# A three-stage convolution, attention and factorisation kernel: per-bank waits and an earlier key-value matrix at the image boundary, Newton's intermediate in PSUM, and a copy moved to ScalarE

**Profile.** One profiled execution on the slowest core, in us unless ns is written; L12 is line 12 of the kernel. 1 busy time (PEld: TensorE's weight loads), 2 busy tenths in 40 slices (PEclk: granted clock), 3 DMA queues, 4 the chain that ended last, 5 costly groups with the idle time before them and its releaser, 6 DMA issues. The chain is left out here.

```text
span 5072.8 us, 71647 instructions
## 1 busy us (share of the span) xinstructions
PE 4762.8 (94%) x23730; PEld 2098.7 (41%) x23730; DVE 3603.9 (71%) x4840; ACT 3974.5 (78%) x4972; POOL 2513.1 (50%) x1767
## 2 busy tenths in 40 slices
PE   4999999869999999999999899999999999996899
PEld 2444444424444444444444344444444444442344
DVE  5888777756777777777777677777777777775554
ACT  2666666648888888888888788888888888885565
POOL 0222222245656655665665665665665566563332
PEclk8999999979999999999999999999999999998899
DMA  2111111033555545445455645455554544544332
GB/s 41 42 43 41 40 43 32 20 59 48 75 75 75 75 73 76 73 73 76 73 74 75 97 72 76 74 75 75 75 75 73 76 73 73 76 74 93 77 78 58
DMA packets 2194309, 338.62 MB, mean 67 GB/s; under 512 B 2176288, under 2 KB 2188864, under 8 KB 2188864
## 3 DMA queue, kind: packets, MB, share of 16 engines
q1 hardware_dynamic: 2192448, 318.47, 39.4%
q10 hardware_dynamic: 1792, 19.27, 1.4%
HBM read 49.74 MB, written 39.22 MB: 18 GB/s over the span
## 5 line engine op out<-in xcount | busy, mean ns | idle before, releaser
L1061 POOL TENSOR_TENSOR nu<-x,y 128x812 f32<-128x812 f32 x600 | 1156.0, 1927 | 1306.3 <-ACT y L1017 1305.6
L1135 DVE TENSOR_TENSOR h<-h,pu 128x406 f32<-128x406 f32 x1200 | 638.2, 573 | 473.1 <-PE pu L958 460.9
L953 PE MATMUL pr<-h,ma 128*64 128x406 f32 x4800 | 934.5, 507 | 39.1 <-DVE nu L1128 19.9
L953 PE MATMUL pu<-nu,mb 128*64 128x406 f32 x4800 | 950.9, 513 | 21.6 <-DVE h L1135 21.5
L958 PE MATMUL pu<-nu,mb 128*64 128x406 f32 x4800 | 950.9, 513 | 0.0
L1128 DVE SCALAR_TENSOR_TENSOR nu<-pr,nu 128x812 f32<-128x812 f32 x600 | 602.4, 1004 | 469.0 <-POOL nu L1061 461.6
L958 PE MATMUL pr<-h,ma 128*64 128x406 f32 x4800 | 931.9, 506 | 0.0
L1013 ACT ACTIVATE y<-pr,cst 128x812 f32<-128x812 f32 x600 | 558.9, 932 | 313.0 <-PE pr L958 313.0
L1123 DVE SCALAR_TENSOR_TENSOR pr<-pr,y 128x812 f32<-128x812 f32 x600 | 602.4, 1004 | 6.3 <-ACT y L1017 6.3
L1015 ACT ACTIVATE y<-y,cst 128x812 f32<-128x812 f32 x600 | 583.6, 973 | 19.6
L1029 ACT ACTIVATE nu<-nu 64x812 f32<-64x812 f32 x600 | 549.8, 916 | 47.8 <-DVE nu L1128 33.5
(11 more groups left out here) (166 smaller groups left out, 5058.4 us busy)
## 6 DMA issues: line engine op xcount, KB each, us to landing
h<-h SPq DMA_DIRECT2D x1152, 210.2 KB, 4.9
xb_scratch<-xp SPq DMA_DIRECT2D x8, 1218.0 KB, 5.7
x<-xb_scratch SPq DMA_DIRECT2D x64, 152.2 KB, 7.2
ha_scratch<-hs SPq DMA_DIRECT2D x64, 152.2 KB, 3.3
ha<-ha_scratch SPq DMA_DIRECT2D x8, 1218.0 KB, 12.1
xin<-in_x ACTq DMA_DIRECT2D x8, 1176.0 KB, 7.4
x<-in_x SPq DMA_DIRECT2D x8, 1176.0 KB, 7.4
x_scratch<-x SPq DMA_DIRECT2D x8, 1176.0 KB, 5.6
```

The source lines that it names most:

```text
L953: nc.tensor.matmul(banks[half, i], middle(i)[:, half], moving(i, 0), start=True, stop=True, skip_group_check=True)
L1061: P.tensor_tensor(nu[:, (b * PAIRS + k) % NUB, :, :, 0:IA], x[:, b, pair(k)].rearrange("p g (j i) -> p g j i", i=IA), y[:, (b * PAIRS + k) ...
L1135: V.tensor_tensor(item, item, pu[:, i, 0:NA].rearrange("p (j w) -> p j w", w=ROW), ALU.mult).then_inc(update_used, 1)
```

**Timings so far.**

| what | value |
|---|---|
| time, median of 3 runs | 5073.66 us (5072.41 to 5074.18) |
| the profiled execution's own time | 5074.55 us |
| its span | 5072.8 us |
| PE busy over the span | 4762.8 us (94%) |
| DVE, ACT, POOL busy over the span | 71%, 78%, 50% |
| `mix`, first and last write of `kvm` (L727) | 110.1 and 978.8 us, 8 writes |
| PE, DVE, ACT busy between them (868.6 us) | 785.43, 698.71, 563.60 us |

**Task.**

```python
h = _bn(x); h = _c1(h, cw1, cb1)                     # 1x1 convolution
h = depthwise 3x3 (h, dw) + db
h = _bn(h); h = _c1(h, cw2, cb2)
x1 = h + x
q, k, v = split(_c1(x1, qkv_w)); qp, kp = _phi(q), _phi(k)   # exp(0.5*(2t - t*t))
kv = einsum('bhnd,bhne->bhde', kp, v)
z = 1.0 / (einsum('bhnd,bhd->bhn', qp, kp.sum(axis=2)) + EPS)
out = einsum('bhnd,bhde->bhne', qp, kv) * z
x2 = x1 + _c1(out, proj_w, proj_b)
xn = (x2 - mu) * rsqrt(var + LN_EPS) * ln_w + ln_b
x3 = x2 + gelu(xn @ mlp_w1 + mlp_b1) @ mlp_w2 + mlp_b2
# second layer
x_norm = layernorm over channels (x3);  t = maximum(x_norm, EPS);  t = t / t.sum(channels)
... 25 factorisation steps, layer norm, MLP
```

**Modification.** Five things are changed, all in `mix`. (1) At the start of a body each of the first four `vps` banks waits for its own last reader (the sums of chunks 3, 4, 5, 6) where all waited for the seventh sum. (2) DVE makes `kvm` of the next image after its fourth Newton step of the channel sum, no longer after the seventh; ACT runs the first Exp of the queries (chunks 0 to 3) after its fourth guess of the sum and the second (chunks 4 to 6) after the seventh, where both came after the seventh. (3) ACT waits by chunk for the slots of `yb` that the sums still use. (4) Newton's intermediate is written over its input in the PSUM bank; `tt` goes. (5) The second centred value is copied from PSUM to `xc` by ACT, no longer by DVE.

```diff
@@ Ring.take
-        last = self.read(k - n) if k >= n else self.before
+        last = self.read(k - n) if k >= n else self.before(k - n) if callable(self.before) else self.before
@@ TensorE body
-                    rv = ring(vps, V_ORDER, V_FIRST, (x1_ready, NCH) if start else (sum_z, NCH * b))
+                    freed, n = (x1_ready, NCH) if start else (sum_z, NCH * b)
+                    rv = ring(vps, V_ORDER, V_FIRST, lambda k: (freed, n + k + 1))
@@ ScalarE
-                def query_exps(b):
-                    for c0, c1 in ((0, 4), (4, NCH)):
-                        part = qa[:, c0 * N:c1 * N]
-                        act.wait_ge(q_squared, NCH * b + c1)
-                        nact(part, part, ACT.Exp, bias=const(Wt, "half"), scale=-0.5).then_inc(qp_ready, 1)
+                def query_exps(b, i):
+                    c0, c1 = ((0, 4), (4, NCH))[i]
+                    part = qa[:, c0 * N:c1 * N]
+                    act.wait_ge(q_squared, NCH * b + c1)
+                    nact(part, part, ACT.Exp, bias=const(Wt, "half"), scale=-0.5).then_inc(qp_ready, 1)
@@ ScalarE body
                     for c in range(NCH):
+                        if c < 3 and not (isinstance(b, int) and b == 0):
+                            act.wait_ge(sum_z, NCH * b - 2 + c)
                         guess("den", c, front, "eps", NCH * b + c + 1, den_log, den_inv)
...
                     act.preload_act_table_set(LN_EXP)
+                    for c in range(NCH):
+                        act.wait_ge(full["ctr2"], NCH * b + c + 1)
+                        nact(chunk(xc, c), bank(front, "ctr2", c)[0:C, 0:N], ACT.Copy).then_inc(xc2_ready, 1)
...
                     for c in range(NCH):
                         guess("sum", c, front, "sum_eps", NCH * b + c + 1, sum_log, sum_inv)
-                    if front:
-                        query_exps(b + 1)
+                        if front and c in (3, NCH - 1):
+                            query_exps(b + 1, c // 4)
@@ VectorE
-                def newton(out, value, eps, guess, tmp, step, n):
+                def newton(out, value, eps, guess, step, n):
-                    V.scalar_tensor_tensor(out=tmp, in0=value, scalar=eps, in1=guess, op0=ALU.add,
+                    V.scalar_tensor_tensor(out=value, in0=value, scalar=eps, in1=guess, op0=ALU.add,
                                            op1=ALU.mult).then_inc(step, 1)
                     dve.wait_ge(step, n)
-                    return V.scalar_tensor_tensor(out=out, in0=tmp, scalar=2.0, in1=guess, op0=ALU.subtract,
+                    return V.scalar_tensor_tensor(out=out, in0=value, scalar=2.0, in1=guess, op0=ALU.subtract,
                                                   op1=ALU.mult, reverse0=True)
@@ VectorE norm
-                    V.scalar_tensor_tensor(out=tt[:, c % 2, :], in0=bank(front, name, c)[0:C, 0:N],
-                                           scalar=LN_EPS if half == 0 else CF_EPS, in1=rr[:, c % 4, :],
+                    v = bank(front, name, c)[0:C, 0:N]
+                    V.scalar_tensor_tensor(out=v, in0=v, scalar=LN_EPS if half == 0 else CF_EPS, in1=rr[:, c % 4, :],
                                            op0=ALU.add, op1=ALU.mult).then_inc(var_t, 1)
...
-                    V.scalar_tensor_tensor(out=chunk(xc, c), in0=tt[:, c % 2, :], scalar=3.0, in1=chunk(xc, c),
+                    V.scalar_tensor_tensor(out=chunk(xc, c), in0=v, scalar=3.0, in1=chunk(xc, c),
                                            op0=ALU.subtract, op1=ALU.mult, reverse0=True).then_inc(xn_ready, 1)
@@ VectorE body
-                    for c in range(NCH):
-                        dve.wait_ge(full["ctr2"], NCH * b + c + 1)
-                        V.tensor_copy(chunk(xc, c), bank(front, "ctr2", c)[0:C, 0:N]).then_inc(xc2_ready, 1)
...
-                    if front:
-                        products(b + 1, front)
+                        if front and c == 3:
+                            products(b + 1, front)
```

More of the change, by code:

```diff
@@ L355, in mix @@
         rr = sb("rr", [C, 4, N])
-        tt = sb("tt", [C, 2, N])
         zz = sb("zz", [C, 2, N])
@@ L648, in _ @@
                 keys(0)
-                query_exps(0)
+                query_exps(0, 0)
+                query_exps(0, 1)
                 turns(act, body)
@@ L735, in body @@
                         newton(zz[:, c % 2, :], bank(front, "den", c)[0:C, 0:N], EPS, yb[:, c % 4, :],
-                               tt[:, c % 2, :], den_t, n).then_inc(den_z, 1)
+                               den_t, n).then_inc(den_z, 1)
                         dve.wait_ge(den_z, n)
@@ L769, in body @@
                         newton(chunk(rs, c), bank(front, "sum", c)[0:C, 0:N], C * EPS, yb[:, c % 4, :],
-                               tt[:, c % 2, :], sum_t, n).then_inc(sum_z, 1)
-                    if front:
-                        products(b + 1, front)
+                               sum_t, n).then_inc(sum_z, 1)
+                        if front and c == 3:
+                            products(b + 1, front)
                     dve.wait_ge(sum_z, NCH * b + NCH)
```

**After the run.** Change in run time: +0.20%.

The changed kernel takes 5084.04 us (median of 12 runs, 5082.31 to 5085.88), the kernel before on the same chip 5073.92 us (12 runs, 5070.07 to 5081.52). The ratio is 1.0020, with a 95% interval of 1.0012 to 1.0029: 10.1 us slower. The profiled execution took 5085.61 us, with a span of 5083.8 us.

What follows compares the result with a forecast made beforehand. VectorE, not TensorE, was taken to bound the image boundary. Gains of 1.0 us about cancel the Exp's 1.2, low clock adds 1.1: seven times 1.3, about 9 us, giving 5082 us, 8 times in 10 between 5062 and 5096.

Steps and rivals of the forecast that it cites:

- The mechanism of the loss: Image boundaries: TensorE's early start gains nothing, its idle moves, and the attention resumes at the lower clock; 1.3 us a step.
- do the early products at the full clock: Image boundaries: TensorE does early, at full clock, the work it did at 0.50 before, then idles some 6 us.
- The late Exp: Image boundaries: first query Exp, ahead of the last three guesses, delays VectorE's last Newton steps and `xp` by about 1.2 us.
- The attention at low clock: Resumed attention: 3 to 6 us at half clock cost 1.5 to 3 us; 1.1 us a step taken.
- The gains: Norms and centred products: shorter second instruction and copies taken from VectorE, together about 1.0 us a step.
- The 0.26 us expected on each second instruction of the norms: Both norms: the second instruction, 874 ns with two SBUF inputs, was to take 0.26 us less.
- ScalarE paces both norms: Both norms: as ScalarE paces them, only some 0.9 us at the first one's end reaches the depthwise taps.
- 0.5 was expected of moving the copy: Before the second norm: 3.88 us of copies off VectorE end TensorE's centred products about 0.5 us earlier; convolution sets norm's start.
- The way to the other side: Attention and first norm: clock holds, first norm's low clock spared, 2 us a step, 5060 us; faster by over 0.2%: 0.20.

**Why the prediction was right.**

The time, 5084.04 us, lies 2 us from the 5082 predicted, and 10.1 us above the kernel before where 8.3 was forecast. The mechanism of the loss was the one predicted. The parts were less exact than the sum, and that the sum came so close was partly luck: two misses went opposite ways.

**The main cause.** Starting TensorE earlier at each boundary between images did not bring the next image's attention forward, since VectorE must first finish the last channel sums and the eight instructions that write `xp`, the finished image (6.3 us). It only moved TensorE's idle time to a worse place. Before, TensorE idled 4.05 to 4.24 us and then worked at half clock while VectorE did `xp`, where it did not hold up the attention. After, it did seven products early, idled 5.5 to 7.25 us, and had half clock (granted clock 0.50) when the attention resumed, where its products, each 1.70 us in place of 0.92, pace every chunk. The stretch from `xp` to VectorE's first depthwise tap went from 25.11 to 27.41 us in the mean of six boundaries, 13.8 us in all. With TensorE held back by one wait for the seventh channel sum and all else as changed, the kernel took 5063.4 us and the stretch 25.09; with the idle time filled by eight useless products, 5065.3 us and 25.02. The Trainium skill's page "TensorE: Matmul & The Clock Gate", section "HAM oscillation — how this bites in real kernels", describes waits between bursts of matmuls after which each burst begins at half rate, paid again at every repetition. The trace agrees: the 0.50 follows the wait, at all seven boundaries.

That TensorE would do the early products at the full clock held at six of seven boundaries; at one, 4.5 us of them had a granted clock of 0.62. It cost nothing that the trace shows, as TensorE idled afterwards all the same.

**The late Exp, predicted at 1.2 us a step: measured 1.21.** The first Exp of the queries takes 1.77 us on ScalarE. It now stands before ScalarE's last three guesses for the reciprocal of the channel sum, so that VectorE, behind the key-value matrix, waits another 0.98 us for the fifth guess, and `xp` starts later. From the first instruction of the keys to `xp` it was 15.50 us in the mean of seven steps and is 16.71; with the whole boundary in the old order it was 15.52 again. That run put the matrix back too, so the share of the Exp is read from the wait in the trace.

**The attention at low clock, taken at 1.1 us a step out of 1.5 to 3: measured 2.30.** The mechanism was right, the size was discounted for a chance that the clock would hold, and it never did. It cost time six times, not seven: the clock was 0.50 at the last boundary too, but in the last image no first convolution shares the attention, and the stretch from the last boundary to the first GELU stayed the same (43.89 and 43.98 us).

**The gains, taken at 1.0 us a step: measured 1.71.** The 0.26 us expected on each second instruction of the norms came out as 0.253 in the mean (874 to 621 ns): its first input lies in PSUM now, and it is no longer slowed while GpSimd works on its multiplications. Before the change, the 27 of 112 beside which GpSimd did nothing took 621 ns, and the 7 that lay wholly within its work 1458 ns; after it, all took 621. The Trainium skill's "GPSIMD Engine Reference", section "Specifications", has the SBUF interfaces shared with VectorE, with contention for VectorE instructions that have two SBUF inputs; the trace agrees, as the norm's first instruction, with one of its inputs in PSUM, took 611 ns before, and no longer than 622 ns under the same GpSimd load. What failed was the step that ScalarE paces both norms, by which nothing of this would come through in the second one. It did: VectorE ended its second norm 2.3 us behind ScalarE's last instruction of it before and 1.4 us after, and that lateness was on the path. In four of seven images the stretch from the first GELU to the query squares went from 60.07 to 58.46 us. Of these 1.61 us, 0.74 came ahead of the second norm, whose start moved forward by that much (0.5 was expected of moving the copy), and 0.87 in the norm itself.

TensorE's wait for ScalarE's square of the first chunk of the queries, behind the second norm, fell by the same 0.87 us, from 2.57 to 1.70 us, and with it the clock changed, which the prediction did not have at this place. Behind the wait of 2.57 us the clock fell in six of seven steps, and the stretch from that square to ScalarE's first instruction on the keys took 4.40 to 5.43 us; behind the wait of 1.70 us it stayed at 1.00 in six of seven, and the stretch took 3.73 us. That is 0.69 us a step in the mean (4.74 to 4.05 us).

In the other three images the stretch from the first GELU to the query squares was 60.15 us, 1.69 more than in the four, and this the prediction did not have at all. TensorE ran ahead of ScalarE's first GELU at the full clock, waited for it, and fell to the lower clock at the head of the MLP. The timeline of the changed kernel in such an image:

```profile
404.58 2.73 ACT L628 ACTIVATE hid<-aps,b 128x448 f32<-128x448 f32 x5
405.27 2.78 PE L439 MATMUL aps<-xc,w 96*128 96x448 f32 x4 [2.56 <-ACT hid L628]
```

and in one of the other four:

```profile
531.36 3.26 ACT L628 ACTIVATE hid<-aps,b 128x448 f32<-128x448 f32 x6
532.05 1.77 PE L439 MATMUL aps<-xc,w 96*128 96x448 f32 x4 [1.06 <-ACT hid L628]
```

The granted clock from 405.3 to 408.3 us was 0.60, from 532 to 535 us 1.00:

```profile
405.30:408.30 3.00, 3.00 (x5) 1.38 (x6) 2.96 (x2) 2.23 (x5) 0.00 (x0) 0.60 0.00 0
```

```profile
532.00:535.00 3.00, 2.95 (x8) 1.49 (x9) 2.96 (x2) 2.62 (x5) 0.00 (x0) 1.00 0.00 0
```

Four products of the same shape take 2.78 us in one and 1.77 us in the other. So the loss and the gain of the clock at these two places, 3 x 1.69 and 7 x 0.69 us, nearly cancel, and what is left of the gains, some 1.7 us a step, is the shorter work. The two misses, attention underrated by 1.2 us and gains underrated by 0.7 us a step, went opposite ways, and the sum came out close.

**The way to the other side.** It was foreseen that the clock might hold through the attention, with the low clock of the first norm spared as well, for 5060 us. The clock did not hold in the changed kernel. Where it did, with TensorE held back or the idle time filled, the kernel took 5063.4 and 5065.3 us; but the first norm gave little, as the stretch from the first depthwise tap to the first GELU fell only from 19.12 to 18.99 us.

**The parts alone.** The PSUM and copy parts without the new boundary took 5064.3 us, 9.4 us less than before; the boundary parts without those took 5096.4 us, 22.7 us more. So the new boundary cost more than the other two parts gave. Which of these two gave how much was not measured apart.

**What to carry to other kernels.**

Before an engine is started earlier, find the work that sets the end of the stretch: if it is another engine's, the early start may only cut the work in two, with the idle time in between, as it did here. For TensorE it matters where that idle time lies, as the low clock came behind it (0.50 at all seven boundaries): place it ahead of products that are hidden, and not ahead of those that pace. A single wait did this here and was worth 20.6 us, some 14 of them in the attention. And an instruction put into the middle of a chain between two engines (here 1.77 us of Exp) delays the whole of what follows on the other one, even where the first engine's total stays the same.

**What the runs showed of the hardware.**

- Idle times of the same length did not always end in the same clock. In the kernel with only the PSUM and copy parts the wait of 1.70 us before a query product was followed by the full clock and 3.73 us to the keys in five of seven images, and by the lower clock and 6.03 us in two. Steps of one program thus differ by up to 2.3 us with nothing changed in them; what decides between the two stays open.
- More matmuls made a program faster: eight products that nobody reads at each boundary took 18.8 us off the changed kernel, and the mean granted clock of the profiled execution rose from 0.969 to 0.975.
- A VectorE instruction of the norms with two SBUF inputs took 621 ns while GpSimd was idle and 1458 ns wholly within GpSimd's work, 874 in the mean; with one input in PSUM it took 621 ns in either case. Writing the intermediate to PSUM and not to SBUF cost the instruction that writes it 12 ns (611 to 623).
